# Between the first attention and the expert stage: projections moved ahead of the last unit's values, other orders on ScalarE and VectorE, scaling on VectorE

## The edit

The projections of groups 0 and 1 are issued directly behind their transposes, ahead of all values of the last unit. ScalarE's subtraction of the mean for xn of group 0 moves behind the last unit's copy and the raw copies of group 2, and its later work is in another order. Scaling xn moves from ScalarE to VectorE, whose order is now by group. The router's weights are split into three parts on GpSimd instead of VectorE.

```diff
--- before.py
+++ after.py
@@ -549,9 +549,7 @@
                     pe.wait_ge(maxed, total_items)
                     mid.turn_att(pe, 0)
                     mid.turn_att(pe, 1)
-                if n - LAG == total_items - NI + 3:
                     mid.project(pe, 0)
-                if n - LAG == total_items - NI + 7:
                     mid.project(pe, 1)
             pe.wait_ge(o_copied, units)
             mid.turn_att(pe, 2)
@@ -610,23 +608,20 @@
             mid.copy_raw(act, 1)
             mid.less_mean_y(act, 0)
             mid.less_mean_y(act, 1)
-            mid.less_mean_x(act, 0)
             finish(units - 1)
             mid.copy_att(act, 2)
             mid.copy_raw(act, 2)
+            mid.less_mean_x(act, 0)
             mid.copy_att(act, 3)
             mid.copy_raw(act, 3)
             mid.less_mean_x(act, 1)
-            for g in (0, 1):
-                mid.scale_x(act, g)
-                mid.copy_x(act, g)
+            mid.copy_x(act, 0)
             mid.less_mean_y(act, 2)
+            mid.copy_x(act, 1)
             mid.less_mean_y(act, 3)
             mid.less_mean_x(act, 2)
-            mid.scale_x(act, 2)
             mid.less_mean_x(act, 3)
             mid.copy_x(act, 2)
-            mid.scale_x(act, 3)
             mid.copy_x(act, 3)
 
         @block.gpsimd
@@ -687,6 +682,7 @@
             pool.wait_ge(split_done, 8 * E)
             nc.gpsimd.memset(mid.half[:], 0.5).then_inc(mid.half_set, 1)
             pool.wait_ge(mid.half_set, 1)
+            mid.split_router(pool)
             for first in (0, 2):
                 for of in (mid.of_y, mid.of_x):
                     of.root(pool, first, mid.half)
@@ -751,15 +747,18 @@
                         scale(n)
                     if e == NI // 2 - 2:
                         inverse(u, NI // 2, NI)
-            for first in (0, 2):
-                mid.biased(dve, first)
-                mid.biased(dve, first + 1)
-                if first == 0:
-                    mid.split_router(dve)
-                mid.residual(dve, first)
-                mid.residual(dve, first + 1)
-                mid.of_x.invert(dve, first)
-                mid.of_x.invert(dve, first + 1)
+            mid.biased(dve, 0)
+            mid.biased(dve, 1)
+            mid.residual(dve, 0)
+            mid.residual(dve, 1)
+            mid.scale_x(dve, 0)
+            mid.biased(dve, 2)
+            mid.scale_x(dve, 1)
+            mid.biased(dve, 3)
+            mid.residual(dve, 2)
+            mid.residual(dve, 3)
+            mid.scale_x(dve, 2)
+            mid.scale_x(dve, 3)
             mid.biased_logits(dve)
 
 
@@ -928,27 +927,28 @@
             self.nc.scalar.activation(self.xn[:, t, :], self.x[:, t, :], ACT.Identity, bias=self.of_x.less[:, t:t + 1]
                                       ).then_inc(self.less_x_ready, 1)
 
-    def scale_x(self, act, g):
-        act.wait_ge(self.of_x.inv_ready, g + 1)
+    def scale_x(self, dve, g):
+        self.of_x.invert(dve, g)
+        dve.wait_ge(self.of_x.inv_ready, g + 1)
         for t in self.tiles(g):
-            act.wait_ge(self.less_x_ready, t + 1)
-            self.nc.scalar.activation(self.xn[:, t, :], self.xn[:, t, :], ACT.Identity, scale=self.of_x.inv[:, t:t + 1]
-                                      ).then_inc(self.xn_ready, 1)
+            dve.wait_ge(self.less_x_ready, t + 1)
+            self.nc.vector.tensor_scalar(self.xn[:, t, :], self.xn[:, t, :], self.of_x.inv[:, t:t + 1], None, ALU.mult
+                                         ).then_inc(self.xn_ready, 1)
 
     def copy_x(self, act, g):
         act.wait_ge(self.x_turned, g + 1)
         self.nc.scalar.copy(self.xT[:, :, GT * g * P:GT * (g + 1) * P],
                             self.turned_x[g % 2].rearrange("p k i n -> p k (i n)")).then_inc(self.xT_ready, 1)
 
-    def split_router(self, dve):
-        dve.wait_ge(self.r_loaded, 32)
+    def split_router(self, pool):
+        pool.wait_ge(self.r_loaded, 32)
 
         def step(i, ins):
             if i:
-                dve.wait_ge(self.split_done, i)
+                pool.wait_ge(self.split_done, i)
             ins().then_inc(self.split_done, 1)
 
-        split3(self.nc.vector, self.r_sb[:], self.parts[:, 0], self.parts[:, 1], self.parts[:, 2], self.rest[:], step)
+        split3(self.nc.gpsimd, self.r_sb[:], self.parts[:, 0], self.parts[:, 1], self.parts[:, 2], self.rest[:], step)
 
     def biased(self, dve, g):
 
```

## What the kernel has to compute

```python
# _L0_attn_ref: heads of 16, causal softmax, then
att = att_h.transpose(0, 2, 1, 3).reshape(n_batch, n_tokens, D)
return att @ W_out + b_out
...
x = x + _layernorm(_L0_attn_ref(_layernorm(x, axis=-1), ...), axis=-1)
x = x + _layernorm(_L0_ffn_ref(_layernorm(x, axis=-1), ...), axis=-1)
# and at the head of _L0_ffn_ref, on that second _layernorm:
logits = jnp.einsum('bsh,eh->bse', x, router_w) + expert_bias
```

## Where the time went without the edit

| | |
|---|---|
| time, median of 3 | 1507.78 us (1507.4 to 1510.18) |
| time of the profiled execution | 1508.19 us |
| its span | 1506.4 us |
| mean granted TensorE clock | 0.808 |
| busy: TensorE, VectorE, ScalarE, GpSimd | 1102.4, 1145.5, 918.3, 468.6 us |

### One profiled run, no edit

The page is one execution under the profiler, slowest core; times in us unless marked ns, Lnnn a source line. Parts: engine busy times, 40 slices in busy tenths (PEclk is TensorE's granted clock), DMA queues, the critical chain, the costliest instruction groups (busy, mean ns, idle before and its releaser), DMA issues. The chain is left out here.

```text
span 1506.4 us, 26800 instructions
## 1 busy us (share of the span) xinstructions
PE 1102.4 (73%) x7861; PEld 517.2 (34%) x7861; DVE 1145.5 (76%) x3595; ACT 918.3 (61%) x1839; POOL 468.6 (31%) x672
## 2 busy tenths in 40 slices
PE   1556666666522699995275899999999999687995
PEld 1112222222212466663152433333323323243554
DVE  4699999999868544443866599999999999377664
ACT  1699999999762244332462466666666676356453
POOL 0133233323213677775100022222222222122331
PEclk9755555555555799998596799999999999788998
DMA  1366777777707222222734211111111111400001
GB/s 56 101 124 137 143 148 128 143 134 140 128 21 197 61 79 78 78 79 87 222 101 148 69 58 57 57 60 56 56 63 53 56 63 37 111 2 1 1 14 43
DMA packets 220767, 127.66 MB, mean 85 GB/s; under 512 B 164352, under 2 KB 200320, under 8 KB 220368
## 3 DMA queue, kind: packets, MB, share of 16 engines
q1 hardware_dynamic: 200576, 100.10, 27.3%
q0 software_dynamic: 6320, 15.54, 3.2%
q10 hardware_dynamic: 13728, 10.30, 2.6%
HBM read 54.33 MB, written 37.62 MB: 61 GB/s over the span
## 5 line engine op out<-in xcount | busy, mean ns | idle before, releaser
L1849 ACT ACTIVATE qkv_made<-qkv_lower 128x1024 f32<-128x1024 f32 (+3 forms) x256 | 208.0, 871 | 93.5 <-PE qkv_lower L1666 93.5
L521 PE MATMUL a_sc<-a_k,a_q 16*128 16x512 bf16 (+3 forms) x384 | 165.4, 504 | 125.5 <-DVE a_mx L704 118.6
L1630 PE MATMUL qkv_upper<-l_k,all_y 64*128 64x512 bf16 (+3 forms) x768 | 209.4, 336 | 48.0 <-DVE qkv_mx L2016 25.4
L2012 DVE CUSTOM_DVE_ANT_0 all_y<-qkv_upper,all_mask 128x384 bf16<-128x384 f32 (+3 forms) x512 | 231.5, 485 | 16.9 <-PE qkv_upper L1630 10.8
L1895 POOL TENSOR_SCALAR_AFFINE_SELECT qkv_made<-qkv_made 128x256 f32<-128x256 f32 x256 | 102.5, 406 | 408.4 <-ACT qkv_made L1849 318.3
L704 DVE CUSTOM_DVE_ANT_0 a_rows<-a_sc,all_mask 128x1024 bf16<-128x1024 f32 (+7 forms) x256 | 192.3, 751 | 8.6 <-PE a_sc L521 8.1
L572 ACT ACTIVATE a_rows<-a_rows 128x1024 bf16<-128x1024 bf16 (+7 forms) x256 | 171.5, 670 | 25.2 <-DVE a_rows L714 25.2
L1666 PE MATMUL qkv_lower<-all_y,l_k 64*128 64x384 bf16 (+3 forms) x768 | 173.3, 329 | 7.0 <-DVE all_y L2033 1.2
L2016 DVE TENSOR_REDUCE qkv_mx<-qkv_upper 128x1 f32<-128x512 f32 x256 | 172.9, 686 | 7.0 <-PE qkv_upper L1630 6.8
L1685 PE MATMUL qkv_upper<-qkv_made,qkv_v_heads 128*32 128x384 f32 (+3 forms) x1920 | 177.5, 433 | 0.0
L581 ACT ACTIVATE a_unread<-a_rows 128x1024 bf16<-128x1024 bf16 (+7 forms) x256 | 171.0, 668 | 0.0
(11 more groups left out here) (255 smaller groups left out, 1916.3 us busy)
## 6 DMA issues: line engine op xcount, KB each, us to landing
qkv_made<-out_rows SPq DMA_DIRECT2D x16, 512.0 KB, 8.0
l_k<-k_rows SPq DMA_DIRECT2D x64, 128.0 KB
o_rows<-qkv_made SPq DMA_DIRECT2D x32, 256.0 KB, 2.0
all_y<-q_rows SPq DMA_DIRECT2D x128, 48.0 KB
a_raw<-in_gate ACTq DMA_DIRECT2D x16, 224.0 KB, 3.2
a_raw<-in_up ACTq DMA_DIRECT2D x16, 224.0 KB, 4.0
ride_wd<-in_down SPq DMA_DIRECT2D x1, 3584.0 KB, 17.6
k_rows<-qkv_parts SPq DMA_DIRECT2D x8, 384.0 KB, 3.2
```

Of the source, the lines that this page charges most:

```text
L521: last = nc.tensor.matmul(sc[:, n % 3, lo // 512, 0:w], q_sb[32 * h:32 * h + hd, u % 2, qb * P:(qb + 1) * P], k_sb[32 * h:32 * h + hd, u % ...
L1630: nc.tensor.matmul(row[:, n % SLOTS, 0:w], q_sb[of_head, u % RING, POS[qb] * P:(POS[qb] + 1) * P], k_sb[of_head, u % RING, lo:lo + w], sta ...
L1849: nc.scalar.activation(probs[:, n % GR, lo:hi], st[:, n % 2, lo:hi], ACT.Exp).then_inc(exp_done, 1)
L2012: nc.vector.tensor_tensor_reduce(out=passed[:, n % SLOTS, 0:w], in0=tile[:, 0:w], in1=mask[:, at:at + w], scale=1.0, scalar=-3e38, op0=ALU ...
```

## A guess before measuring

The prediction took the order of ScalarE's work behind the first attention as the bound. It summed 10.2 us up to the third residual group and about 1.2 in the tail to 11.4 us, forecasting 1496.3 us, between 1492.5 and 1500.5.

## Measured

Faster: a run takes 0.91% less time than it did.

| | before | after |
|---|---|---|
| time, median of 4 | 1508.98 us (1507.40 to 1511.09) | 1496.01 us (1495.64 to 1496.76) |
| profiled execution: time, span | 1508.19, 1506.4 us | 1496.76, 1494.9 us |
| TensorE's first transpose of the attention starts | 401.01 | 399.62 |
| addition of the router's bias starts | 457.46 | 443.65 |
| the stretch between the two | 56.45 us | 44.03 us |

The medians lie 13.0 us apart. The ratio estimated from all runs is 0.9909, 95% interval 0.9897 to 0.9921, or 11.9 to 15.5 us saved. The stretch from the first transpose of the attention to the router's bias, which holds all that was changed, became 12.42 us shorter.

A forecast was written before the change was run, and what follows sets the result against it.

The forecast's parts named there:

- the order of ScalarE's work: Behind the first attention: the order in which ScalarE takes its work bounds the stretch, neither TensorE nor summed busy time.
- The projections can start near 403.1: First half: groups 0 and 1 project near 403.1 instead of 406.92; raw copies end near 408.7, residual groups near 419.
- The last unit's values start about 4 us late: Last unit's values: start some 4 us later, but end kept at 415.5 since their transposes land late anyway.
- The copy of the last unit starts 7.1 us earlier: ScalarE's attention copy ahead of the second half: starts at 415.5 instead of 422.63, 7.1 us earlier.
- The moved mean subtraction gives back 1.7 us: ScalarE, ahead of the last raw copies: subtraction for x costs 1.7 us of the gain; copies end near 425.5.
- The third residual group starts near 430.5: VectorE, second half: third residual group starts near 430.5 instead of 440.76, 10.2 us saved.
- The tail from there to the router's bias: Tail to the biased logits, 16.7 us: scaling on VectorE, 0.28 us a tile against 1.70 a group, saves about 1.2.
- The sum was 11.4 us: Whole stretch to the router's bias: 11.4 us saved in all, with the logits near 446.
- What follows only shifts: Behind the logits: later work waits for them and should only shift.
- the longer stay at 0.50: Experts' stage: some 24 us longer at TensorE's lower granted clock would give back the 11 us; time 1508.

## Review

### Why the prediction was right

The main cause: ScalarE, busy only 60% of the stretch between the first transpose of the attention and the router's bias, reached late the pieces of its queue that others waited for. Three moves took 12.42 us out of the stretch's 56.45 us. TensorE issued the first half's projections earlier, so that ScalarE was through with the first half sooner (5.6 us); scaling went to VectorE, which does four tiles in 0.88 us against 1.70 (4.6 us); and ScalarE and VectorE took the second half group by group (2.4 us). The kernel's time fell by 13.0 us (medians 1508.98 to 1496.01; ratio 0.9909, interval 0.9897 to 0.9921).

The prediction named the order of ScalarE's work as the bound. The runs bear this out in part, as late projections and ScalarE's order hold up the same copy of the last unit. Behind the first transpose it started at 21.62 us before, at 16.05 with the early projections alone, at 16.94 with the whole change but for them, and at 14.54 with all of it. Once the projections were early, moving the group of mean subtractions from ahead of that copy was worth nothing; that move alone in the kernel before was not run.

What each move is worth in that stretch, added one after another to the kernel before:

- projections of the first half ahead of the last unit's values: 5.6 us (56.45 to 50.88); undone alone in the changed kernel they cost only 2.4 (44.03 to 46.42), as the other orders free the same copy in part
- ScalarE's mean subtraction of x of group 0 behind the last unit's copy: -0.2 us (to 51.05); with it put back ahead of the copy the changed kernel had 43.52 instead of 44.03. Both are of the size of what TensorE's clock does here, so the move is worth nothing that can be told
- order of the second half by group: 2.4 us (to 48.62)
- scaling on VectorE: 4.6 us (48.62 to 44.03)
- the split of the router's weights on GpSimd: nothing (43.98 with it back on VectorE)

Step by step, with times counted from the first transpose and put on the time base of before (401.01):

- The projections can start near 403.1, and the raw copies of group 1 end near 408.7: measured 403.21 and 408.25. VectorE's first two residual groups end near 419: measured 418.5.
- The last unit's values start about 4 us late yet end at 415.5, because their DMA transposes land late anyway: they started 3.4 us later, waited 2.62 us for a DMA after three pairs of items and ended at 415.51, as before. With early projections alone in the kernel before, the last value ended at 14.48 us behind the first transpose (14.50 before), and the copy's lead of 5.57 us was there in full at the end.
- The copy of the last unit starts 7.1 us earlier: measured 7.08 (21.62 to 14.54 behind the first transpose).
- The moved mean subtraction gives back 1.7 us ahead of the last raw copies, which end near 425.5 (its terms give 425.8): they ended at 425.70. The size is right in part by luck. The subtraction cost 1.04 us, as ScalarE had idled 0.48 us at this place before; another 0.56 went in the projections and raw copies of group 3, where TensorE's granted clock was 0.50 after and 0.81 before.
- The third residual group starts near 430.5: it started at 430.62, and VectorE's wait of 7.51 us for ScalarE ahead of it was gone.
- The tail from there to the router's bias shrinks from 16.7 us by about 1.2 to 15.5: this term was mis-sized. The tail measured 14.42, a saving of 2.3. The prediction priced a scaled group at 1.12 us (four times 0.28); four in a row took 0.88. And before, ScalarE scaled group 2, subtracted the mean of group 3, copied and scaled group 3 before TensorE could transpose that group: 5.97 us from the end of VectorE's statistics (448.51) to those transposes (454.48). After, VectorE scales group 3 beside TensorE's work on group 2, and the scaled group waits 1.47 us for TensorE (ready at 439.22, transposed at 440.69); the same way takes 3.85 us (436.84 to 440.69). That the transposes, copies and routing of the two groups still run one behind the other was right.
- The sum was 11.4 us and the stretch gave 12.42. The time fell by 13.0, and the 0.6 between the two is within what the ratio allows (11.9 to 15.5 us saved). That the forecast of 1496.3 came within 0.3 us of 1496.01 is partly luck: it was counted down from 1507.78, and the kernel before measured 1508.98 in the comparison, 1.2 more, while the saving was 1.6 more than the sum.
- What follows only shifts: the experts' stage ran at a granted clock of 0.95 in the 100 us that answer to the 0.96 of before, so the longer stay at 0.50 that the prediction named as the way to no gain did not come. Of 13.8 us lead at the router's bias 11.5 were left at the end of the profiled execution; times of the kernel before spread by 3.7 us, and what took this part was not settled.

The two stretches of 100 us in the experts' stage, before and then after (us, PE busy, PEld, DVE, ACT, POOL, granted clock, DMA share, GB/s):

```profile
500.00:600.00 100.00, 95.87 (x558) 64.72 (x559) 48.61 (x125) 39.50 (x118) 74.13 (x76) 0.96 0.24 74
```

```profile
486.00:586.00 100.00, 95.56 (x550) 64.44 (x551) 47.42 (x122) 39.51 (x118) 73.17 (x75) 0.95 0.23 72
```

On the scaling, the Trainium skill, in "ScalarE: Activation LUTs", section Rules for kernel authors, says that multiplications belong on VectorE rather than ScalarE, up to about 3 times faster per element in bf16 for operations with one source. The traces agree in direction: 284 ns against 498 for one 128x256 tile, 0.88 against 1.70 us for four. At this size the factor is 1.8 to 1.9. The Trainium skill, in "Perfetto Trace Analysis", section Identifying the Most-Contended Engine, takes the engine with the highest occupancy as the first to optimize. By that rule ScalarE (33.78 of 56.50 us) came ahead of VectorE (31.60) by little, and 6.8 us of scaling taken off ScalarE gave 4.6. The occupancy does not show the largest piece: it came from the order on TensorE, busy 20.99 us.

### What to carry to other kernels

Where no engine is full, follow one engine's queue across the end of a stage and ask of each instruction what it waits for and what stands behind it. When work of an early group stands ahead of a copy that frees a whole second half, first look at why its input comes late: projections issued earlier freed the copy 5.57 us earlier and brought the whole 5.57, while moving the waiting subtraction behind the copy after that freed the copy 1.4 us earlier and the end not at all, since the work still had to be done ahead of the next raw copies. What a move is worth depends on the others: the early projections gave 5.6 us alone and cost 2.4 when undone last. Work put ahead of DMA-paced work was free here, since that work caught up before its last transfer landed (3.4 us late at the start, 0.00 at the end). An engine's busy time counted only where something waited for it: 6.8 us of scaling moved off ScalarE gave 4.6 us, and 0.8 us moved off VectorE into GpSimd's idle time gave nothing, since VectorE waited there anyway.

### What the runs showed of the hardware

TensorE's granted clock in the short bursts behind the attention differed between traced executions of nearly the same work. In the first 6.64 us behind the first transpose it was 0.50, the lower of its two levels (1.2 of 2.4 GHz), in the changed kernel. In the kernel that differed only in one mean subtraction of ScalarE, later in time than this burst, it was 0.76, so part of the stretch ran at the upper level. In the 10 us before, both stood at 0.50, with TensorE busy 3.72 and 3.67 us (first line the changed kernel, second the other; us, PE busy, PEld, DVE, ACT, POOL, granted clock, DMA share, GB/s):

```profile
399.62:406.26 6.64, 5.77 (x35) 3.19 (x36) 5.46 (x28) 4.44 (x10) 0.00 (x0) 0.50 1.11 208
```

```profile
402.50:409.14 6.64, 5.41 (x64) 3.61 (x64) 5.61 (x30) 4.70 (x11) 0.00 (x0) 0.76 1.10 206
```

At the higher clock the last pairs of raw copies follow each other every 0.85 us instead of 1.07, and VectorE's first residual group starts 0.2 us earlier (9.65 against 9.86 behind the first transpose).

The same happened where TensorE transposes and projects group 3. In 5.5 us there the granted clock was 0.81 in the kernel before and 0.50 in the changed one (first line before, second after):

```profile
426.51:432.01 5.50, 2.90 (x20) 1.61 (x18) 4.78 (x24) 4.00 (x11) 1.01 (x1) 0.81 0.00 0
```

```profile
420.12:425.62 5.50, 2.92 (x16) 1.64 (x16) 4.39 (x23) 4.41 (x11) 1.10 (x1) 0.50 0.16 48
```

From the start of ScalarE's copy of group 3's transposed attention to the end of its last raw copy it took 3.00 us before (428.18 to 431.18) and 3.56 after (420.75 to 424.31). The kernel with early projections alone also had the higher clock there (0.88 in 4.5 us, and 3.00 us); the one that had the mean subtraction moved as well had 0.50 and 3.57. So the -0.2 us of that move would be about +0.4 at the same clock (an estimate from these two). Whether the order had a hand in the clock stays open. Differences of up to half a microsecond between kernels here can therefore come by way of the clock.
